# Attention over 4096 context rows: preparation of the next head pair dealt out over all 32 steps of a pair

## The chip, the core and the metric

The kernel runs on one core of one Trainium2 chip. The metric is the device time of one execution in microseconds; the median of three runs counts. The core's engines are TensorE (PE in the profile, its weight loads PEld), VectorE (DVE), ScalarE (ACT), GpSimd (POOL) and the DMA queue of SyncE (SPq). Each works through its own list of instructions in order and waits on semaphores for the others.

## What is computed

A block of three layers on 256 rows of 256 numbers: cross attention over 4096 context rows of 192 numbers (16 heads of 64), causal self attention with one shared key and value head, and a mixture of experts. The change touches the cross attention alone:

```python
q = heads(x @ Wq); k = heads(context @ Wk); v = heads(context @ Wv)   # 16 heads of 64
scores = einsum('bhid,bhjd->bhij', q, k) * scale                       # 256 x 4096 a head
attn = softmax(scores, axis=-1)
out = einsum('bhij,bhjd->bhid', attn, v)
return concat_heads(out) @ Wo + bo                                     # added to x
```

## The kernel before

The 16 heads are worked in 8 pairs. A pair's 4096 context rows are 32 steps t of 128 rows (TILES). In step t TensorE makes the scores of both heads (`scores`, L1075 to L1087, four products into one of two banks), ScalarE the exponentials twice, in float32 (`probs`, L520) and in float16 (`probs_hi`, L527), GpSimd the difference of the two (`probs_lo`, L472), and TensorE weighs the values with both parts, `weigh_hi` two steps and `weigh_lo` four steps behind. In steps 3 and 5 (DVE_HI) VectorE makes `probs_hi` by a cast (L763). The scores of step t wait for `probs_hi` of step t - 2, since there are two banks.

While a pair is weighed, the next one is prepared (`prepare`, L1052 for TensorE, L536 for ScalarE, L669 for VectorE). From the next pair's weights come the queries (L992), the keys in 8 chunks of 512 rows (five products each, L1012), the values in 8 groups of 512 rows (20 products each, L1025), and 32 maximum products (L1039), whose largest scores by query are what the exponentials subtract. Keys and values leave their bank in two parts: ScalarE evicts the high part in float16 (L543, L557), VectorE then makes the remainder from the same bank (L692, L711). VectorE reduces each maximum product (L678); these have two banks, so product j waits for the reduction of j - 2. The weights are split into two float16 parts on VectorE (`split_weights`, L620), the queries likewise (L654), and `stack_queries` (L714) lays the queries out as the scores need them: four copies, and two row copies of the maxima once TensorE's `max_rows` (L1042) has them.

The order is written out by hand. All preparation lies in steps 8 to 31: queries at step 8, keys at 9 to 16, two maximum products a step at 11 to 26, value groups 0 to 5 at steps 17 to 28, group 6 behind step 31 and group 7 in step 1 of the pair itself. Keys and values take turns on two banks. There is one query stack, so its copies wait for the last scores of the old pair, and the next pair's first scores wait for them. At the turn VectorE also takes the output of the old pair (`take_output`, `normalise`, `take_transposed`, `add_output`, L726 to L755); TensorE transposes and projects it at steps 4 and 6.

On the DMA queue `restack` (L346) copies the key parts into `k_st` in four groups of 1024 rows, each once its keys are there and the old pair's scores of these rows are done. The loops run 7 times over one pair; the first 8 steps of pair 0 and the last 24 of pair 7 stand outside and carry no preparation.

Of the kernel before, what the change touches and what calls it, by code (L numbers as in the profile page):

```python
# [77 lines left out]
V_STEPS = (17, 19, 21, 23, 25, 28)  # L78
V_STEPS_FIRST = (17, 18, 19, 21, 24, 27, 28, 30)
# [6 lines left out]
DVE_HI = (3, 5)  # L86
# [12 lines left out]
def build(nc, x, ctx_main, ctx_tail, w_kv, w_q, w_o, bo, w_sq, w_sk, w_sv, w_proj, router_w,  # L99
          router_b, w1, w3, w2, out):  # L100
    with ExitStack() as stack:
# [105 lines left out]
        w_split = sem("w_split")  # L207
        q_ready, q_taken = sem("q_ready"), sem("q_taken")
        q_padded = sem("q_padded")
        kv_ready = sem("kv_ready")  # L210
# [37 lines left out]
        def kv_group(g):  # L248
            return kv_b[g % 2][:, :].rearrange("p (t n) -> p t n", n=HD)
# [10 lines left out]
        def wait_ctx_split(engine, j):  # L260


            engine.wait_ge(ctx_hi_ready, 2 * (j + 1))
            engine.wait_ge(ctx_lo_ready, j + 2)
            if j > 0:
                engine.wait_ge(ctx_pool_lo, j)

# [56 lines left out]
        def _(sp_q):  # L324
# [16 lines left out]
            sp_q.wait_ge(w_split, 2)  # L341
# [35 lines left out]
            with sp_q.Fori(0, PAIRS - 1) as i:  # L377

                def now(value):
                    return sp_q.snap(sp_q.to_reg(value))  # L380

                after_next = now(i + 2)
                split = now(i * 2 + 4)
                parts = [now((i + 1) * CHUNKS + 2 * (g + 1)) for g in range(RESTACKS)]
                former = [now(i * TILES + 8 * (g + 1)) for g in range(RESTACKS)]
                w_o_i = w_o[bass.ds(i, 1), :, :].rearrange("a p d -> (a p) d")
                w_kv_i = w_kv[bass.ds(after_next, 1), :, :].rearrange("a p d -> (a p) d")
                w_q_i = w_q[bass.ds(after_next, 1), :, :, :].rearrange("a p c d -> (a p) c d")
                sp_q.wait_ge(x_added, i + 1)
                sp_q.dma_start(o_raw[:, :], w_o_i).then_inc(o_loaded, 16)  # L390
                sp_q.wait_ge(w_split, split)
                sp_q.dma_start(kv_raw[:, :], w_kv_i).then_inc(kv_loaded, 16)
                sp_q.wait_ge(q_ready, after_next)
                sp_q.dma_start(q_raw[:, :, :], w_q_i).then_inc(q_loaded, 16)
                for g in range(RESTACKS):
                    restack(g, parts[g], former[g])
            sp_q.wait_ge(wo_ready, PAIRS - 1)
            sp_q.dma_start(o_raw[:, :], w_o[PAIRS - 1]).then_inc(o_loaded, 16)
            sp_q.wait_ge(kv_loaded, 16 * (PAIRS + 1))
            sp_q.wait_ge(q_loaded, 16 * (PAIRS + 1))  # L400
# [8 lines left out]
        def _(pool):  # L409
# [14 lines left out]
            const(pool.memset(q_st[:, A2:B2 + 1, :], 0.0))  # L424
# [76 lines left out]
        def _(act):  # L501
# [13 lines left out]
            def step(p, t, first=False, last=False):  # L515
# [5 lines left out]
                if last or (not first and t in DVE_HI):  # L521
                    return
                if not first:
                    act.wait_ge(hi_weighed, p * TILES + t + 1 - PROBS)
                    if t - 1 in DVE_HI:
                        act.wait_ge(hi_ready, p * TILES + t)
# [9 lines left out]
            def prepare(n, t, former=True):  # L536
                if K_STEP <= t < K_STEP + CHUNKS:
                    c = t - K_STEP
                    act.wait_ge(kv_ready, n * (CHUNKS + GROUPS) + c + 1)
                    if former:  # L540
                        act.wait_ge(restacked[c // 2], n * 96)
                        act.wait_ge(max_ready, n * MAXES)
                    act.activation(k_hi[:, tokens(CHUNK * c, CHUNK)], kv_b[c % 2][:, :], ACT.Copy,  # L543
                                   scale=1.0 / W_SCALE).then_inc(k_hi_ready, 1)
                    if not former and c >= POOL_K:
                        copy(c - POOL_K, kv_b[c % 2])
                steps = V_STEPS if former else V_STEPS_FIRST
                if t in steps:
                    values(n, steps.index(t), former)

            def values(n, g, former=True):
                act.wait_ge(kv_ready, n * (CHUNKS + GROUPS) + CHUNKS + g + 1)
                if former:
# [3 lines left out]
                act.activation(v_part(g, HD), kv_group(g), ACT.Copy, scale=1.0 / W_SCALE).then_inc(v_hi_ready, 1)  # L557
                if not former and g < POOL_V:
                    copy(CHUNKS - POOL_K + g, kv_b[g % 2])
# [3 lines left out]
            for t in range(HEAD, TILES):  # L563
                prepare(0, t, False)
# [6 lines left out]
            with act.Fori(0, PAIRS - 1) as i:  # L571
                for t in range(HEAD, TILES):
                    step(i, t)
                    prepare(i + 1, t)
                values(i + 1, GROUPS - 2)
                for t in range(HEAD):
                    step(i + 1, t)
                    if t == 3:
                        values(i + 1, GROUPS - 1)
            for t in range(HEAD, TILES):  # L580
                step(PAIRS - 1, t, last=True)

# [28 lines left out]
        def _(dve):  # L611
# [8 lines left out]
            def split_weights(n, former=True):  # L620
                dve.wait_ge(kv_loaded, n * 16 + 16)
                if former:
                    dve.wait_ge(kv_ready, n * (CHUNKS + GROUPS))
# [751 lines left out]
```

## Time and profile before

| | |
|---|---|
| median of 3 runs | 563.09 us (560.6 to 566.57) |
| the profiled execution, its time | 563.09 us |
| its span from the first to the last instruction | 561.4 us |
| first scores of pair 0 | at 51.76 us |
| seven pairs (last 24 steps of one, first 8 of the next) | 60.66 to 460.40 us |
| last 24 steps of pair 7 | 460.4 to 488.0 us |
| output, self attention and experts | 488.0 to 561.4 us |
| mean granted TensorE clock | 0.979 |

In timeline rows the first number is the start in microseconds from the span's start, the second the duration in microseconds (of several instructions, if xN is over 1); the bracket is the engine's idle time before it and what ended it. Instructions of one engine overlap at their ends, so the cost of one in a row of them is read from start to start. PEclk in a table of windows is the granted clock as a share of 2.4 GHz.

### The profile page before, as it was taken

Reading aid. Unit: us, or ns where it says so; the run is one execution under the profiler, and the core shown is the slowest. Engines: PE = TensorE matmul, PEld = TensorE weight load, DVE = VectorE, ACT = ScalarE, POOL = GpSimd, SP = SyncE. Lnnn points to the kernel's source line nnn. Section 1 sums busy time; section 2 is a strip of 40 time slices with the busy share of each in tenths; the row PEclk is TensorE's granted clock in tenths of the full one; section 3 lists DMA queues with packets and bytes.
Section 4 is the critical chain, followed back from the end, with each engine's and each line's share of the span. In section 5 each row is a group of like instructions: output and inputs, shape, how many; then the busy total and the mean of one; then the engine's idle time right before and its main releaser. Section 6 shows DMA issues by size and latency. Waiting matters only on the chain.

```text
span 561.4 us, 16130 instructions
## 1 busy us (share of the span) xinstructions
PE 510.6 (91%) x5678; PEld 398.8 (71%) x5678; DVE 432.3 (77%) x750; ACT 371.4 (66%) x693; POOL 323.6 (58%) x289
## 2 busy tenths in 40 slices
PE   4887999899989998999899989998999897789997
PEld 4455768776876687668776877687768786675796
DVE  7788488678877886788677868787878759967774
ACT  3565877677777776877777777777777775317511
POOL 7385856684668466856685568566856675400000
PEclk9998999899999998999999999999999989999999
DMA  8948932214221422142214131413131300000000
GB/s 204 229 107 207 262 85 57 60 51 98 56 56 52 98 56 56 37 112 55 57 37 108 39 78 30 95 38 90 41 93 38 90 19 1 2 2 2 1 1 19
DMA packets 25161, 39.56 MB, mean 70 GB/s; under 512 B 4528, under 2 KB 9392, under 8 KB 25136
## 3 DMA queue, kind: packets, MB, share of 16 engines
q1 hardware_dynamic: 25136, 39.23, 28.9%
q8 instruction: 15, 0.25, 0.2%
q14 instruction: 10, 0.08, 0.0%
HBM read 13.79 MB, written 0.26 MB: 25 GB/s over the span
## 4 chain that ended last, share of the span: by engine, by line
PE 72%; DVE 13%; issue 6%; ACT 3%; DMA 3%; SPq 2%; DVEq 0%; POOL 0%; ACTq 0%
PE bank L1012 12%; PE bank L1025 11%; PE bank L1085 9%; PE bank L1039 9%; PE bank L1086 9%; PE bank L1101 8%; PE bank L1111 4%; DMA v<-in_ctx_tail 3%; PE bank L1287 3%; DVE probs_hi L763 2%; DVE q_st L719 2%; DVE max_part L678 2%; ACT probs L520 1%; PE bank L1295 1%; PE bank L1232 1%
## 5 line engine op out<-in xcount | busy, mean ns | idle before, releaser
L472 POOL TENSOR_TENSOR probs_lo<-probs,probs_hi 128x512 f16<-128x512 f32 x244 | 286.7, 1187 | 151.5 <-ACT probs_hi L527 132.3
L520 ACT ACTIVATE probs<-bank 128x512 f32<-128x512 f32 x256 | 153.5, 599 | 92.3 <-PE bank L1086 70.4
L678 DVE TENSOR_REDUCE max_part<-bank 128x1 f32<-128x512 f32 x256 | 166.0, 684 | 16.6 <-PE bank L1039 16.4
L1085 PE MATMUL bank<-q_st,k_st 128*128 128x256 f16 x512 | 128.8, 278 | 23.3 <-DVE q_st L724 17.3
L527 ACT ACTIVATE probs_hi<-bank 128x512 f16<-128x512 f32 x218 | 129.8, 595 | 5.6 <-DVE probs_hi L763 5.6
L1086 PE MATMUL bank<-q_st,k_st 128*128 128x256 f16 x512 | 128.9, 278 | 0.0
L1101 PE MATMUL bank<-v,probs_hi 128*128 128x129 f16 x1024 | 101.5, 222 | 6.3 <-DVE probs_hi L802 6.2
L1101 PEld LDWEIGHTS bank<-v,probs_hi 128*128 128x128 f16 x1024 | 77.3, 99 | 31.9 <-DVE probs_hi L802 9.5
L1039 PE MATMUL bank<-k_hi,q_pad 128*128 128x512 f16 x256 | 94.5, 379 | 1.8 <-DVE max_part L678 1.5
L1085 PEld LDWEIGHTS bank<-q_st,k_st 128*128 128x128 f16 x512 | 50.3, 98 | 31.8 <-DVE q_st L724 15.9
L1111 PE MATMUL bank<-v,probs_lo 128*128 128x65 f16 x1024 | 72.3, 194 | 0.6 <-POOL probs_lo L472 0.4
L692 DVE SCALAR_TENSOR_TENSOR k_lo<-bank,k_hi 128x512 f16<-128x512 f32 x59 | 40.8, 691 | 28.0 <-ACT k_hi L543 27.8
L1086 PEld LDWEIGHTS bank<-q_st,k_st 128*128 128x128 f16 x512 | 50.7, 99 | 15.9
L1025 PE MATMUL bank<-kv_lo,ctx_hi 128*128 128x128 f16 x256 | 57.6, 225 | 0.0
L1025 PE MATMUL bank<-kv_hi,ctx_lo 128*128 128x128 f16 x256 | 57.6, 225 | 0.0
L1025 PE MATMUL bank<-kv_hi,ctx_st 128*128 128x128 f16 x256 | 57.5, 225 | 0.0
L1025 PE MATMUL bank<-kv_hi,ctx_hi 128*128 128x128 f16 x256 | 57.5, 225 | 0.0
L1025 PE MATMUL bank<-kv_lo,ctx_st 128*128 128x128 f16 x256 | 57.4, 224 | 0.0
L1111 PEld LDWEIGHTS bank<-v,probs_lo 128*128 128x128 f16 x1024 | 55.1, 98 | 1.5 <-POOL probs_lo L472 0.5
L557 ACT ACTIVATE v<-bank 128x512 f16<-128x512 f32 x64 | 38.6, 604 | 16.6 <-PE bank L1025 16.6
L711 DVE SCALAR_TENSOR_TENSOR v<-bank,v 128x512 f16<-128x512 f32 x57 | 38.9, 683 | 9.2 <-ACT v L557 8.9
L543 ACT ACTIVATE k_hi<-bank 128x512 f16<-128x512 f32 x64 | 38.2, 597 | 10.9 <-PE bank L1012 6.2
(178 smaller groups left out, 792.6 us busy)
## 6 DMA issues: line engine op xcount, KB each, us to landing
k_st<-k_hi SPq DMA_DIRECT2D x128, 128.0 KB, 2.3
k_st<-k_lo SPq DMA_DIRECT2D x64, 128.0 KB, 2.3
kv_raw<-in_w_kv SPq DMA_DIRECT2D x9, 256.0 KB, 2.7
w_sb<-in_w SPq DMA_DIRECT2D x1, 1280.0 KB, 13.2
q_raw<-in_w_q SPq DMA_DIRECT2D x9, 128.0 KB, 2.5
probs<-in_ctx_main SPq DMA_DIRECT2D x2, 512.0 KB, 7.3
probs<-in_ctx_tail SPq DMA_DIRECT2D x4, 256.0 KB, 9.0
v<-in_ctx_main SPq DMA_DIRECT2D x2, 512.0 KB, 11.9
```

What stands on the lines that cost most here:

```text
L472: pool.tensor_tensor(probs_lo[:, t % PROBS, :], probs[:, t % PROBS, :], probs_hi[:, t % PROBS, :], ALU.subtract).then_inc(lo_ready, 1)
L520: act.activation(probs[:, t % PROBS, :], score_b[t % 2][:, :], ACT.Exp).then_inc(probs_ready, 1)
L527: act.activation(probs_hi[:, t % PROBS, :], score_b[t % 2][:, :], ACT.Exp).then_inc(hi_ready, 1)
L678: dve.tensor_reduce(max_part[:, j % 4, j // 4:j // 4 + 1], banks[j % len(banks)][:, :], AX_X, ALU.max).then_inc(max_taken, 1)
L692: dve.scalar_tensor_tensor(k_lo[:, sl], kv_b[c % 2][:, :], 1.0 / W_SCALE, k_hi[:, sl], ALU.mult, ALU.subtract).then_inc(k_lo_ready, 1)
L1012: ins = pe.matmul(kv_b[c % 2][:, :], w[:, at:at + P], data[:, tokens(CHUNK * c, CHUNK)], start=(s == 0), stop=(s == 4))
L1025: ins = pe.matmul(kv_b[g % 2][:, j * P:(j + 1) * P], data[:, tokens(P * (GROUP * g + j), P)], w[:, at:at + P], start=(s == 0), stop=(s == 4))
L1039: pe.matmul(banks[j % len(banks)][:, :], q_pad[:, a, h * P:(h + 1) * P], k_hi[:, tokens(CHUNK * c, CHUNK)], start=True, stop=True).then_in ...
L1085: pe.matmul(o, k_st[:, one, sl], q_st[:, one, :], start=True, stop=False)
L1086: ins = pe.matmul(o, k_st[:, two, sl], q_st[:, two, :], start=False, stop=True)
L1101: ins = pe.matmul(out_b[a][:, h * O_COLS:(h + 1) * O_COLS], probs_hi[:, t % PROBS, at:at + P], v[:, t, a, 0:O_COLS], start=(t == 0 and h = ...
L1111: ins = pe.matmul(out_b[a][:, h * O_COLS + HD:(h + 1) * O_COLS], probs_lo[:, t % PROBS, at:at + P], v[:, t, a, HD:O_COLS], start=False, st ...
```

## The change

The preparation of pair n + 1 is dealt out over all 32 steps of pair n. Key chunks come at steps 2, 4, ... 16, value groups 0 to 5 at 13, 16, 19, 22, 25 and 29, groups 6 and 7 at steps 1 and 9 of the pair itself. The 32 maximum products lie in steps 4 to 27, mostly one a step, and all stand ahead of the weighing. Keys use the first of the two banks only, values the second only; VectorE makes each remainder one step behind its eviction. The queries of the pair after next are multiplied at step 31 and split at step 0. There are two query stacks in turn, so that four of the six copies are made at step 7 and only the two row copies at step 30. The weights of keys and of values are split apart from each other (steps 20 and 10). The output is taken at step 3, normalised at step 4, transposed at 5, projected at 6. ScalarE makes all `probs_hi`, VectorE's casts go. The first 8 steps of pair 0 now carry preparation, those of pair 7 no longer; the loops run 3 times over two pairs, and one pair stands behind them.

The core of the diff. Constants, buffers, banks and the DMA queue:

```diff
-V_STEPS = (17, 19, 21, 23, 25, 28)
-V_STEPS_FIRST = (17, 18, 19, 21, 24, 27, 28, 30)
+V_STEPS = (13, 16, 19, 22, 25, 29)
+LATE_V_STEPS = (1, 9)
+KEY_STEPS = (2, 4, 6, 8, 10, 12, 14, 16)
+MAX_COUNTS = {4: 1, 5: 2, 6: 1, 7: 2, 8: 1, 9: 1, 10: 1, 11: 1, 12: 1, 13: 2, 14: 1, 15: 1, 16: 1, 17: 2, 18: 1,
+              19: 2, 20: 2, 21: 1, 22: 2, 23: 2, 24: 1, 25: 1, 26: 1, 27: 1}
+V_SPLIT_STEP, SPLIT_STEP, M4_LATE, ROWS_LATE, NEXT_Q_STEP = 10, 20, 28, 30, 31
+V_STEPS_FIRST = (17, 18, 19, 21, 24, 27, 28)
-DVE_HI = (3, 5)
...
-        q_st = sb("q_st", [P, 4, N], F16)
+        q_both = sb("q_both", [P, 2, 4, N], F16)
...
+        def k_bank(c, former):
+            return kv_b[0] if former else kv_b[c % 2]
+        def v_bank(g, former):
+            return kv_b[1] if former else kv_b[g % 2]
...
+                    sp_q.wait_ge(wk_split, split)
+                    sp_q.wait_ge(wv_split, split)
+                    sp_q.dma_start(kv_raw[:, :], w_kv_p).then_inc(kv_loaded, 16)
```

VectorE (`pair_start` are steps 0 to 7; the last loop is steps 8 to 31):

```diff
+            def split_weights(n, at, done, former_sem):
+                sl = slice(at, at + 2 * P)
+                dve.tensor_scalar(kv_hi[:, sl], kv_raw[:, sl], W_SCALE, None, ALU.mult).then_inc(done, 1)
+                dve.scalar_tensor_tensor(kv_lo[:, sl], kv_raw[:, sl], W_SCALE, kv_hi[:, sl],
...
+            def prepare(n, odd, t, more=True):
+                if t - 1 in KEY_STEPS:
+                    keys(n, KEY_STEPS.index(t - 1))
+                if t - 1 in V_STEPS:
+                    values(n, V_STEPS.index(t - 1))
+                for j in max_places(t):
+                    part_max(n, j)
+                if t == SPLIT_STEP and more:
+                    split_weights(n + 1, 0, wk_split, k_ready)
+                if t == M4_LATE:
+                    maxima(n)
+                if t == ROWS_LATE:
+                    stack_rows(n, odd)
...
+            def pair_start(p, odd, t, more=True):
+                n = p + 1
+                if t == 0 and more:
+                    split_queries(n)
+                late_values(p, t)
+                if t == 3:
+                    take_output(p - 1)
+                if t == 4:
+                    normalise(p)
+                if more:
+                    prepare(n, 1 - odd, t)
+                if t == 5:
+                    take_transposed(p, kv_b[1])
+                if t == 7:
+                    add_output(p)
+                    if more:
+                        dve.wait_ge(scores_ready, p * TILES)
+                        stack_queries(n, 1 - odd)
...
+            split_weights(1, 0, wk_split, k_ready)
             dve.wait_ge(consts, QK_CONSTS)
-            stack_queries(0, False)
+            stack_queries(0, 0)
+            stack_rows(0, 0)
...
+                for t in range(HEAD, TILES):
+                    late_values(p, t)
+                    if t == V_SPLIT_STEP:
+                        split_weights(p + 1, 2 * P, wv_split, v_ready)
+                    prepare(p + 1, 1 - odd, t, more)
```

TensorE (the first lines are of `keys`):

```diff
+                    if c == 0:
+                        pe.wait_ge(q_taken, n * 2 + 2)
+                    else:
+                        pe.wait_ge(k_lo_ready, n * CHUNKS + c)
...
+            def prepare(n, t, more=True):
+                for j in max_places(t):
+                    max_scores(n, j)
+                if t in KEY_STEPS:
+                    keys(n, KEY_STEPS.index(t))
+                if t in V_STEPS:
+                    values(n, V_STEPS.index(t))
+                if t == ROWS_LATE:
+                    max_rows(n)
+                if t == NEXT_Q_STEP and more:
+                    queries(n + 1)
...
+            def pair_start(p, odd, t, more=True):
+                scores(p, odd, t)
...
+                if t == 5:
+                    wait_values(GROUPS - 1, p)
+                    transpose_output(p, kv_b[1])
+                if t == 6:
+                    project_output(p)
+                late_values(p, t)
+                if more:
+                    prepare(p + 1, t)
+                if t == 3:
+                    weigh_hi(p, 0)
+                if t >= 3:
+                    weigh_hi(p, t - HI_LAG)
+                if t >= LO_LAG:
+                    weigh_lo(p, t - LO_LAG)
```

## Rows read from the trace of the kernel before

**Rows 1.** Part 1 of the page: busy time of each engine.
```profile
PE 510.6 (91%) x5678; PEld 398.8 (71%) x5678; DVE 432.3 (77%) x750; ACT 371.4 (66%) x693; POOL 323.6 (58%) x289
```

**Rows 2.** Windows of the first two of the seven pairs, and of the last steps.
```profile
60.66:117.99 57.33, 54.29 (x632) 42.89 (x631) 43.48 (x71) 42.51 (x79) 37.14 (x34) 0.97 0.35 91
117.99:174.26 56.27, 52.71 (x631) 41.41 (x632) 45.38 (x73) 42.60 (x79) 37.76 (x33) 1.00 0.27 65
...
460.40:488.00 27.60, 21.24 (x298) 17.03 (x296) 25.97 (x36) 14.55 (x25) 16.99 (x14) 1.00 0.01 2
```
The columns are the window and its length, then busy time (and instructions) of PE, PEld, DVE, ACT and POOL, the granted clock, the DMA share and GB/s.

**Rows 3.** Timeline of TensorE: starts of neighbouring steps, and of a maximum product.
```profile
298.63 0.38 PE L1039 MATMUL bank<-k_hi,q_pad 128*128 128x512 f16 x1
...
298.85 0.27 PE L1085 MATMUL bank<-q_st,k_st 128*128 128x256 f16 x1
...
465.28 0.27 PE L1085 MATMUL bank<-q_st,k_st 128*128 128x256 f16 x1
...
466.07 0.27 PE L1085 MATMUL bank<-q_st,k_st 128*128 128x256 f16 x1
```

**Rows 4.** The chain that ended last: start, duration, what.
```profile
80.11 1.12 PE bank L1025 x20
...
121.79 1.08 PE bank L1012 x5
...
171.82 0.86 PE bank L1131 x4
```

**Rows 5.** Timeline of the turn of a pair: the query stack and the next scores.
```profile
331.09 0.49 DVE L718 COPY q_st<-q_nat 64x512 f16<-64x512 f16 x1 [1.38 <-PE bank L1086]
...
334.13 0.42 DVE L723 CAST q_st<-bank 1x256 f16<-1x256 f32 x1
334.58 0.41 DVE L724 CAST q_st<-bank 1x256 f16<-1x256 f32 x1
...
335.05 0.28 PE L1085 MATMUL bank<-q_st,k_st 128*128 128x256 f16 x1 [2.15 <-DVE q_st L724]
```

**Rows 6.** Windows before and behind that turn.
```profile
308.85:332.00 23.15, 23.15 (x335) 20.10 (x333) 18.34 (x32) 19.09 (x36) 15.58 (x14) 1.00 0.15 36
...
336.00:339.50 3.50, 3.50 (x33) 3.20 (x31) 2.57 (x5) 1.84 (x4) 2.45 (x2) 0.52 0.01 1
```

**Rows 7.** Timeline of VectorE and ScalarE: remainder, reductions, an eviction.
```profile
308.30 0.69 DVE L692 SCALAR_TENSOR_TENSOR k_lo<-bank,k_hi 128x512 f16<-128x512 f32 x1 [0.41 <-ACT k_hi L543]
308.91 1.28 DVE L678 TENSOR_REDUCE max_part<-bank 128x1 f32<-128x512 f32 x2
...
332.47 0.60 ACT L557 ACTIVATE v<-bank 128x512 f16<-128x512 f32 x1 [0.19 <-PE bank L1025]
```

**Rows 8.** Timeline of GpSimd in a heavy step, and of taking the output.
```profile
298.51 1.16 POOL L472 TENSOR_TENSOR probs_lo<-probs,probs_hi 128x512 f16<-128x512 f32 x1 [1.14 <-ACT probs_hi L527]
...
336.87 0.76 DVE L731 COPY o_parts<-bank 128x258 f32<-128x258 f32 x2 [1.15 <-PE bank L1111]
...
338.49 1.33 DVE L743 TENSOR_TENSOR o_norm<-o_both,inv_sum 128x128 f32<-128x128 f32 x2
```

**Rows 9.** Single lines: duration in ns, shortest/median/longest, first and last start.
```profile
L624 DVE TENSOR_SCALAR kv_hi<-kv_raw x8: 417/1076/2101, 9.6 to 402.1; 128x512 f16<-128x512 f32 x8
L626 DVE SCALAR_TENSOR_TENSOR kv_lo<-kv_raw,kv_hi x8: 693/1528/1533, 11.8 to 403.0; 128x512 f16<-128x512 f32 x8
L718 DVE COPY q_st<-q_nat x8: 285/493/494, 47.9 to 444.7; 64x512 f16<-64x512 f16 x8
L743 DVE TENSOR_TENSOR o_norm<-o_both,inv_sum x16: 277/1126/1239, 109.8 to 491.0; 128x128 f32<-128x128 f32 x16
```

**Rows 10.** Timeline of the start of pair 0 and its end of light steps.
```profile
48.02 2.37 POOL L464 TENSOR_TENSOR v<-probs,v 128x512 f16<-128x512 f32 x2 [1.27 <-ACT probs L534]
...
51.76 0.27 PE L1085 MATMUL bank<-q_st,k_st 128*128 128x256 f16 x1 [2.20 <-DVE q_st L724]
...
60.50 1.10 PE L992 MATMUL bank<-xt,q_raw 128*128 128x256 f32 x4
```

More of the change, by code:

```diff
@@ L266, in wait_ctx_split, with max_places @@
                 engine.wait_ge(ctx_pool_lo, j)
+        def max_places(t):
+            first = sum(n for step, n in MAX_COUNTS.items() if step < t)
+            return range(first, first + MAX_COUNTS.get(t, 0))
         def max_banks(former):
@@ L520, in step @@
                 act.activation(probs[:, t % PROBS, :], score_b[t % 2][:, :], ACT.Exp).then_inc(probs_ready, 1)
-                if last or (not first and t in DVE_HI):
+                if last:
                     return
@@ L534, in copy, with keys @@
                 act.activation(copy_buffer(m), psum[:, :], ACT.Copy, scale=1.0 / W_SCALE).then_inc(copied, 1)
[L536 to L549, printed above, removed]
+            def keys(n, c, former=True):
+                act.wait_ge(k_ready, n * CHUNKS + c + 1)
+                if former:
+                    act.wait_ge(restacked[c // 2], n * 96)
+                    act.wait_ge(max_ready, n * MAXES)
+                psum = k_bank(c, former)
+                act.activation(k_hi[:, tokens(CHUNK * c, CHUNK)], psum[:, :], ACT.Copy,
+                               scale=1.0 / W_SCALE).then_inc(k_hi_ready, 1)
+                if not former and c >= POOL_K:
+                    copy(c - POOL_K, psum)
             def values(n, g, former=True):
-                act.wait_ge(kv_ready, n * (CHUNKS + GROUPS) + CHUNKS + g + 1)
-                if former:
+                act.wait_ge(v_ready, n * GROUPS + g + 1)
+                if g == GROUPS - 1:
+                    act.wait_ge(hi_weighed, n * TILES + 1)
+                elif former:
                     act.wait_ge(lo_weighed, (n - 1) * TILES + GROUP * (g + 1))
@@ L570, in _ @@
                 step(0, t, True)
[L571 to L579, printed above, removed]
+                prepare(1, t)
+            with act.Fori(0, (PAIRS - 2) // 2) as i:
+                for odd in range(2):
+                    pair_end(i * 2 + odd)
+            pair_end(PAIRS - 2, False)
             for t in range(HEAD, TILES):
                 step(PAIRS - 1, t, last=True)
+                late_values(PAIRS - 1, t)
             def take_queries(c, psum, made):
@@ L654, in split_queries @@
             def split_queries(n, former=True):
+                psum = q_bank(former)
                 dve.wait_ge(q_ready, n + 1)
@@ new lines, in pair_end @@
+            def pair_end(p, odd, more=True):
+                for t in range(HEAD, TILES):
+                    scores(p, odd, t)
+                    late_values(p, t)
+                    prepare(p + 1, t, more)
+                    weigh_hi(p, t - HI_LAG)
+                    weigh_lo(p, t - LO_LAG)
+                for t in range(HEAD):
+                    pair_start(p + 1, 1 - odd, t, more)
+            with pe.Fori(0, (PAIRS - 2) // 2) as i:
+                for odd in range(2):
+                    pair_end(i * 2 + odd, odd)
```

365 lines of the change are left out of this document (184 added, 181 removed).

## Prediction

> **What bounds the kernel now.** I read the busy shares first, then busy time by pair, then the timeline of one pair, and last the spread of single instructions. The page puts TensorE at 91% [rows 1]. The windows show seven equal pairs between 60.66 and 460.40 us, 399.7 us or 57.1 each, then 27.6 us for the last 24 steps and 73.4 us of other stages that the change doesn't touch [rows 2]. ScalarE is busy for 42.6 us of a pair, GpSimd for 37.5, VectorE for 45.
>
> TensorE's own work in a pair, priced by starts of neighbouring instructions: a bare step (four scores products, four high and four low weighing products) takes 0.79; a key chunk 1.08, a value group 1.12, a maximum product 0.22 [rows 3, 4]. So 32 x 0.79 + 8 x 1.08 + 8 x 1.12 + 32 x 0.215 = 49.8; queries (0.9 without the tail of the last product [rows 10]), projection (0.9 [rows 4]), output transposes and row products (0.4 together) make 52.0. A pair takes 57.1, so 5.1 us of it is loss. The timeline shows where: not in steps 8 to 31, where TensorE is busy 23.15 of 23.15 us [rows 6], but at the turn of the pair. The four copies of the query stack start at 331.09, when the last scores have read the old stack; two row copies end at 334.99; the next scores start at 335.05 after 2.15 us of idle time [rows 5]. Then 336.0 to 339.5 runs at 0.52 of the full clock, 1.2 instead of 2.4 GHz nearly throughout [rows 6]. A pair at clock 1.00 takes 56.27, one at 0.97 57.33 [rows 2], so this costs 1.1 more in five of the seven. The remainder (some 2 us) is waiting in the eight light steps 0 to 7, which have nearly no preparation to fill gaps with.
>
> **The change part by part.** TensorE's products stay the same; they are dealt out anew. Per pair:
>
> *Second query stack.* Four copies move to step 7, only the two row copies stay at the turn (step 30, before the scores that need them). The 2.15 us wait goes, and the clock fall behind it. What is late next is worked out below.
>
> *Two more exponentials on ScalarE* (VectorE's casts go): ScalarE idles 14 us a pair [rows 2] and takes no longer per step than TensorE, so nothing; VectorE is freed of two casts.
>
> *Single banks for keys and for values.* A chain from one chunk to the next: ScalarE starts 0.19 after the products, takes 0.60, VectorE's remainder 0.69 [rows 7], with hand-overs 1.6 us. Between chunks TensorE has one whole step, the rest of its own and the next scores, 2.0 at least. Hidden, as long as VectorE is at most 0.4 late.
>
> *SP's queue.* The restacking copies of a pair now stand behind the value split of step 10. They are needed by step 0 of the next pair, over 20 steps later: nothing.
>
> *VectorE in order.* This is what matters. A reduction costs 0.61 back to back, as does a remainder [rows 7]. Maximum products have two banks, so each waits for the reduction two before it; whatever stands on VectorE ahead of that reduction stalls TensorE. Steps 3 to 23 put 34 us of VectorE work against 37 of TensorE. I walked the queues step by step, from T = 0 at the first scores of a pair. The uncertain prices are VectorE's operations between SBUF tensors, which wait for GpSimd. GpSimd's 1.16 us subtraction [rows 8] runs back to back at the turn now. The stack's four copies take 3.04 there, from 331.09 to 334.13 [rows 5]; one copy at its fastest 0.28 [rows 9], two of the four are half as large, so four about 1.0. Normalising takes 2.2, from the end of the output's copies at 337.63 to 339.82 [rows 8], at shortest 1.4 with 0.28 for each of its two products [rows 9]. A weight split's two operations are 1.11 at their shortest and 2.6 at their median [rows 9]; half a split 0.55 to 2.9 (each of the two waiting for a whole subtraction). GpSimd will be busy 37 of 56 us, two thirds, so I take values between: stack 2.2, normalising 1.7, half a split 1.3.
>
> The Trainium skill, "SBUF — State Buffer", section "SBUF: two separate sides", says that VectorE and GpSimd take a shared port pair as an exclusive lock held for a whole instruction. The trace agrees: the same operation takes 0.42 or 2.10 us [rows 9]. By that rule at its worst every copy, product and half split would wait, which is the second rival below; by the shortest times of the rows none would, the third.
>
> The walk. *Steps 0 to 7:* the last low weighing of the old pair ends at T = 3.3, the output is taken at 4.25 (behind a value remainder) to 5.0, the first key remainder follows to 5.9, normalising to 7.6, one reduction to 8.2, the second key remainder to 8.8, two reductions to 10.0, the transposed output is copied by 10.4. TensorE needs 0.9 for step 0 (scores and three late weighings), 1.9 for step 1 (value group), 1.6 for step 2 (key chunk), 0.9, 2.1 (maximum product, key chunk) and 1.4 for steps 3 to 5, then 0.4 for scores, and waits 0.1 for the output's copies: it reaches the projection at 9.4 and waits 1.0. This stage ends at 14.1 instead of 13.0. *Steps 8 to 12:* VectorE does a key remainder, two reductions, the output addition and the stack (13.4 to 18.0), then a reduction to 18.6, a key remainder to 19.2, a reduction to 19.8, a value remainder to 20.4, the value split to 21.7, step 10's reduction to 22.3, a key remainder to 22.9. TensorE comes to step 12's maximum product at 22.2 and waits for 22.4, to the key chunk at 22.7 and waits for 23.1: 0.6, and 0.2 at steps 8 and 10 each. *Steps 17 to 24*, counted from the end of step 19's value products: ScalarE's eviction ends at 0.8, VectorE's remainder at 1.45, step 20's two reductions at 2.65, the key split at 3.95, step 21's reduction at 4.6. TensorE has 0.3 of step 19, 1.2 and 1.0 of steps 20 and 21, 0.2 of waiting and 0.7 of step 22, and stands at that step's second maximum product at 3.4: it waits 1.25. Three waits of 0.2 come at steps 18, 21 and 24. *Steps 25 to 31:* none; VectorE has little there.
>
> Sum of waits: 1.1 + 1.0 + 1.9 = 4.0. A pair takes 52.0 + 4.0 = 56.0 instead of 57.1. So most of what is won at the turn is given back in waits for reductions.
>
> **The ends.** The start: VectorE's key split for pair 1 (0.55 to 2.9) is queued ahead of the first stack, whose row copies release the first scores at 51.76 after 2.20 idle [rows 10]. GpSimd's last two subtractions there end at 50.39 [rows 10]; behind the split the two copies that wait for them now no longer do: net +0.6. Pair 0 has no output of a former pair: its steps 0 to 7 take 10.9 instead of 14.1, with later steps nearly as above: 51.7. The last pair's light steps have no preparation: GpSimd's eight subtractions (9.3) and the projection chain give 10.5. Its 24 steps are bound by VectorE (26.0 of 27.6 busy [rows 2]); one value remainder goes in: 28.2.
>
> First scores to the end of the steps: before 488.0 - 51.76 = 436.2. After: 51.7 + 6 x 56.0 + 10.5 + 28.2 = 426.4, and 0.6 later in starting: 9.2 less. The profiled execution had a span of 561.4 and a time of 563.09, which is also the median of the runs: 563.1 - 9.2 = 553.9, **554 us**.
>
> *Bounds.* With all copies at their shortest, waits fall to 2.3 a pair: 54.3, in all 543 us. With the stack at 3.04, normalising at 2.2 and each half split 1.0 over my value, 59.5 a pair: 6.7 pairs' worth of 3.5 is 23 more, 577 us.
>
> **Rivals.** *TensorE's clock falls in every pair.* Against: in the last 24 steps, with waits of 0.5 to 0.9 in every second step, it stays at 1.00 [rows 2]; my largest wait is 1.3. For: the fall at the turn came after 2.15 us idle, in five of seven pairs, so the border may be near. Price 1.1 a pair [rows 2]: 554 + 7 = 561 us, no change.
>
> *VectorE and GpSimd block each other (the other side).* Place: the key split of step 20, the value split of step 10 and the stack of step 7, each with TensorE's maximum products behind it. For: at the median a split takes more than twice its shortest time now [rows 9]; against: it does so beside a GpSimd without a gap, which here has 19 us of pause. Each us that these take beyond my values comes nearly whole onto TensorE. From 2.2 us a pair on (58.2) the kernel is slower by over 1%; at 59.5 it takes 577 us.
>
> *GpSimd is hardly ever in the way.* 54.3 a pair, 543 us. For: the shortest times are seen, each, in some pair or at the start [rows 9]; against: only where GpSimd stands still.
>
> *The spread does nothing*, as the light steps are held by GpSimd anyway: eight subtractions take 9.3 us, and the light steps take 11.7 now. Against: GpSimd has pauses of 1.14 us between subtractions in the heavy steps [rows 8], and the order holds it to four steps behind. It adds nothing to the others.
>
> **How the numbers follow.** Forecast, 548 to 559: 0.45. GpSimd hardly in the way, below 548: 0.14. Clock falls, or blocking in part, 559 to 569: 0.21. Blocking, slower than 569: 0.20. About 1% (5.6 us) is what a measurement of this kernel can tell from no change. Faster by more (below 557.5) are the second case and most of the first, 0.53; within 1%, 0.27; slower, 0.20. A range from 541 to 571 leaves out some 0.02 below and 0.17 above; the forecast's own range is 548 to 559.
>
> **What would show it.** Right: no wait for the stack at the turn, the next scores follow the last low weighing; waits of TensorE for reductions (not for scores or evictions) at steps 8 to 12 and, longest, at step 22; about 1 us before the projection; clock at 1.00 through the pairs; 56 us from pair to pair. The forecast is wrong if half splits take over 2 us beside GpSimd, if the clock falls at the projection or at step 22, or if VectorE has no queue at step 10, in which case a pair comes to 54.

## The result, and the profile after

The changed kernel takes 572.48 us (median of 7 runs, 570.35 to 575.72) where the kernel before took 563.09 in the same number of runs: 1.0152 of the time before, 95% interval 1.0102 to 1.0202. Forecast were 554 us, 541 to 571. The profiled execution took 575.72 us with a span of 574.0. Cut at the first scores of each pair, the spans go as follows (the forecast's column is its own sum; its last 24 steps, 28.2 us up to 488.0, are 29.5 when cut as here):

| stretch, us | before | forecast | after |
|---|---|---|---|
| up to the first scores | 51.8 | 52.4 | 54.2 |
| pair 0 | 54.6 | 51.7 | 53.6 |
| pairs 1 to 6 | 342.4 | 336.0 | 352.6 |
| pair 7, light steps | 11.1 | 10.5 | 10.7 |
| pair 7, 24 steps | 29.5 | 29.5 | 29.7 |
| output, self attention, experts | 72.1 | 72.1 | 73.2 |
| span | 561.4 | 552.2 | 574.0 |

So 16.6 of the 21.8 us that the forecast missed lie in pairs 1 to 6. Page and windows of the changed kernel (columns as in [rows 1, 2]):

```profile
PE 509.8 (89%) x5678; PEld 386.1 (67%) x5678; DVE 414.1 (72%) x752; ACT 376.1 (66%) x707; POOL 320.0 (56%) x289
```

```profile
107.77:165.97 58.20, 53.91 (x635) 40.61 (x633) 42.86 (x72) 43.35 (x81) 36.87 (x33) 1.00 0.27 65
165.97:227.27 61.30, 54.95 (x636) 41.27 (x633) 41.45 (x72) 43.29 (x81) 36.86 (x33) 0.97 0.26 62
227.27:285.45 58.18, 53.89 (x636) 40.60 (x633) 42.82 (x72) 43.34 (x81) 36.86 (x33) 1.00 0.27 65
285.45:346.49 61.04, 55.08 (x636) 41.36 (x633) 41.45 (x72) 43.28 (x81) 36.86 (x33) 0.97 0.26 62
346.49:404.69 58.20, 53.92 (x636) 40.60 (x634) 42.84 (x72) 43.34 (x81) 36.88 (x33) 1.00 0.26 64
404.69:460.39 55.70, 53.06 (x631) 39.97 (x629) 40.94 (x70) 42.86 (x81) 36.28 (x33) 1.00 0.26 60
```

VectorE has 18 us less to do, GpSimd and TensorE about what they had, and no engine is nearer to its limit than before. Two things are to be seen. A pair takes 58.2 us, not 56.0. And two of the six take 3 us more, each the pair in which a turn of the two-pair loop begins; the others are called undisturbed below. What TensorE waits for in one of the 58.2 us pairs (timeline, the rows with a wait of 0.2 us or more):

```profile
236.41 0.41 PE L1215 MATMUL bank<-ident,o_norm 128*128 128x128 f32 x2 [0.84 <-DVE o_norm L807]
239.12 1.13 PE L1224 MATMUL bank<-o_raw,o_norm_t 128*128 128x256 f32 x4 [1.02 <-DVE o_norm_t L813]
251.30 0.39 PE L1131 MATMUL bank<-k_hi,q_pad 128*128 128x512 f16 x1 [0.25 <-DVE max_part L725]
251.90 0.39 PE L1102 MATMUL bank<-ctx_hi,kv_hi 128*128 128x512 f16 x1 [0.21 <-DVE k_lo L733]
271.79 0.39 PE L1131 MATMUL bank<-k_hi,q_pad 128*128 128x512 f16 x1 [1.89 <-DVE max_part L725]
...
285.45 0.27 PE L1180 MATMUL bank<-q_both,k_st 128*128 128x256 f16 x1
```

Together 4.21 us, all for VectorE. The last row is the turn: the next pair's scores follow with no wait, where 2.15 us stood [rows 5], and the clock stays at 1.00. In VectorE's and GpSimd's timelines of that pair the late operations stand like this:

```profile
233.91 2.36 DVE L807 TENSOR_TENSOR o_norm<-o_both,inv_sum 128x128 f32<-128x128 f32 x2
...
268.97 0.82 DVE L673 TENSOR_SCALAR kv_hi<-kv_raw 128x256 f16<-128x256 f32 x1
269.83 1.31 DVE L675 SCALAR_TENSOR_TENSOR kv_lo<-kv_raw,kv_hi 128x256 f16<-128x256 f32 x1
271.06 1.87 DVE L725 TENSOR_REDUCE max_part<-bank 128x1 f32<-128x512 f32 x3
```

```profile
233.80 2.32 POOL L499 TENSOR_TENSOR probs_lo<-probs,probs_hi 128x512 f16<-128x512 f32 x2 [0.60 <-ACT probs_hi L552]
```

Each of the two normalising products lasts about as long as one GpSimd subtraction, 1.18 us beside 1.16. The key split (the rows of `kv_hi` and `kv_lo`) takes 2.1 us, the reduction behind it starts at 271.06, and the maximum product at 271.79 comes only after it. The two longer pairs hold, at the first instruction of a loop turn, a wait that no engine ends:

```profile
184.35 0.39 PE L1180 MATMUL bank<-q_both,k_st 128*128 128x256 f16 x1 [2.60 <-issue]
...
303.43 0.39 PE L1180 MATMUL bank<-q_both,k_st 128*128 128x256 f16 x1 [2.21 <-issue]
```

Behind both, TensorE runs at half clock for some 2.7 us; the first of them:

```profile
184.35:187.00 2.65, 2.65 (x9) 1.30 (x10) 0.69 (x1) 1.09 (x2) 0.26 (x1) 0.50 0.18 56
```

The page lists instruction loading as a DMA queue (packets, MB, share). The kernel before:

```profile
q8 instruction: 15, 0.25, 0.2%
```

The changed kernel:

```profile
q8 instruction: 50, 0.82, 0.6%
```

Before, no such packet was moved from 180 to 420 us; after, 24 in that stretch.

### The profile page after: what moved, and what is told of

It is laid out like the page before. It is cut to its first block, busy times and chain, and to the rows that moved or that the text cites. A ratio compares the mean times of both kernels' runs of the same rounds, so it can differ in the third digit from the quotient of the medians.

```text
span 574.0 us, 15799 instructions
## 1 busy us (share of the span) xinstructions
PE 509.8 (89%) x5678; PEld 386.1 (67%) x5678; DVE 414.1 (72%) x752; ACT 376.1 (66%) x707; POOL 320.0 (56%) x289
## 4 chain that ended last, share of the span: by engine, by line
PE 60%; DVE 17%; issue 12%; ACT 4%; DMA 3%; SPq 1%; DVEq 1%; POOL 1%; ACTq 0%; POOLq 0%
PE bank L1117 11%; PE bank L1102 9%; DVE max_part L725 7%; PE bank L1196 7%; PE bank L1131 7%; PE bank L1180 6%; PE bank L1181 6%; PE bank L1206 3%; DMA v<-in_ctx_tail 3%; PE bank L1400 3%; PE bank L1224 1%; PE bank L1408 1%; PE bank L1345 1%; DVE k_lo L733 1%; ACT k_hi L567 1%
## 5 line engine op out<-in xcount | busy, mean ns | idle before, releaser
L499 POOL TENSOR_TENSOR probs_lo<-probs,probs_hi 128x512 f16<-128x512 f32 x244 | 282.9, 1170 | 165.2 <-ACT probs_hi L552 146.1
L552 ACT ACTIVATE probs_hi<-bank 128x512 f16<-128x512 f32 x232 | 138.0, 595 | 0.0
L1180 PE MATMUL bank<-q_both,k_st 128*128 128x256 f16 x512 | 127.0, 275 | 6.2 <-issue 4.8
L1181 PE MATMUL bank<-q_both,k_st 128*128 128x256 f16 x512 | 127.3, 275 | 0.0
L1196 PE MATMUL bank<-v,probs_hi 128*128 128x129 f16 x1024 | 99.9, 220 | 6.4 <-DVE probs_hi L886 5.6
L1131 PE MATMUL bank<-k_hi,q_pad 128*128 128x512 f16 x256 | 87.8, 383 | 15.5 <-DVE max_part L725 14.1
L1196 PEld LDWEIGHTS bank<-v,probs_hi 128*128 128x128 f16 x1024 | 75.4, 98 | 37.8 <-DVE probs_hi L886 8.5
L1180 PEld LDWEIGHTS bank<-q_both,k_st 128*128 128x128 f16 x512 | 49.8, 97 | 11.6 <-issue 6.6
L1117 PE MATMUL bank<-kv_hi,ctx_st 128*128 128x128 f16 x256 | 56.1, 219 | 0.0
L1117 PE MATMUL bank<-kv_hi,ctx_lo 128*128 128x128 f16 x256 | 56.1, 219 | 0.0
L1117 PE MATMUL bank<-kv_lo,ctx_hi 128*128 128x128 f16 x256 | 56.1, 219 | 0.0
L1181 PEld LDWEIGHTS bank<-q_both,k_st 128*128 128x128 f16 x512 | 50.1, 98 | 3.9
```

What stands on the lines that cost most here:

```text
L499: pool.tensor_tensor(probs_lo[:, t % PROBS, :], probs[:, t % PROBS, :], probs_hi[:, t % PROBS, :], ALU.subtract).then_inc(lo_ready, 1)
L552: act.activation(probs_hi[:, t % PROBS, :], score_b[t % 2][:, :], ACT.Exp).then_inc(hi_ready, 1)
L1117: ins = pe.matmul(v_bank(g, former)[:, j * P:(j + 1) * P], data[:, tokens(P * (GROUP * g + j), P)], w[:, at:at + P], start=(s == 0), stop= ...
L1131: pe.matmul(banks[j % len(banks)][:, :], q_pad[:, a, h * P:(h + 1) * P], k_hi[:, tokens(CHUNK * c, CHUNK)], start=True, stop=True).then_in ...
L1180: pe.matmul(o, k_st[:, one, sl], q_stack(odd)[:, one, :], start=True, stop=False)
L1181: ins = pe.matmul(o, k_st[:, two, sl], q_stack(odd)[:, two, :], start=False, stop=True)
```

## The experiments

Three theories. *Order and length*: VectorE's operations in its own memory grow to the length of GpSimd's subtractions, and what stands behind them in VectorE's order holds TensorE. *Turning back*: TensorE stops where its two-pair loop branches back. *Start*: the new order ahead of the first scores costs time. Ratios are to the kernel before, run on the same chip; the changed kernel's is 1.0152.

**E1, the kernel before, TensorE's loop over two pairs.**

```diff
-            with pe.Fori(0, PAIRS - 1) as i:
+            def pair(i):
...
+            with pe.Fori(0, (PAIRS - 2) // 2) as k:
+                for odd in range(2):
+                    pair(k * 2 + odd)
+            pair(PAIRS - 2)
```

> The kernel before, whose TensorE loop of 7 turns over one pair is written as 3 turns over two pairs and one pair behind them; the instructions and their order are the same. If the longer loop body is what stops TensorE where the loop turns back (2.60 and 2.21 us in the changed kernel, 3.1 us a turn with the half clock behind), two such stops of 2 to 3 us appear, where the second and the third turn begin, and the time rises from 563 to about 569 (567 to 571). If the stop comes from something else that the change made (a late buffer, the other engines' longer loops), no stop appears and the time stays within 2 us of 563.

568.69 us, ratio 1.0146 (1.0071 to 1.0221). The stops appear in its timeline, at the second and the third turn, and nowhere else:

```profile
172.44 0.28 PE L1085 MATMUL bank<-q_st,k_st 128*128 128x256 f16 x1 [2.54 <-issue]
...
290.65 0.28 PE L1085 MATMUL bank<-q_st,k_st 128*128 128x256 f16 x1 [3.20 <-issue]
```

Instruction loading rises from 0.25 to 0.80 MB with the same work done in the same order. Nothing else of the change is in this kernel, so the loop over two pairs costs 0.7 to 2.2% by itself.

**E2, the changed kernel, TensorE's loop written out.**

```diff
-            with pe.Fori(0, (PAIRS - 2) // 2) as i:
-                for odd in range(2):
-                    pair_end(i * 2 + odd, odd)
+            for p in range(PAIRS - 2):
+                pair_end(p, p % 2)
```

> The changed kernel, with TensorE's loop written out (no branch back); the other engines keep their loops of two pairs. If TensorE's own branch back costs the 2.60 and 2.21 us and the clock behind them, both stops go, all seven pairs take 58.2 us, and the time falls by 6 us, from 572.5 to about 566.5 (565 to 568). If the stop is fetching new instructions as such, a kernel written out stops in every pair, and the time rises. If it is another engine's loop, nothing changes.

563.71 us, ratio 1.0039 (1.0007 to 1.0071): 1.1% or 6 us less than the changed kernel. No stop is left and pairs 1 to 5 are alike, at clock 1.00; the first two:

```profile
106.89:165.14 58.25, 53.94 (x635) 40.55 (x633) 42.91 (x72) 43.35 (x81) 36.81 (x33) 1.00 0.27 65
165.14:223.47 58.33, 54.02 (x635) 40.55 (x633) 42.99 (x72) 43.27 (x81) 36.81 (x33) 1.00 0.26 64
```

It still loads 0.74 MB of instructions, straight ahead, and does not stop for them. So it is not the amount loaded that costs, but a load that TensorE has to wait for at the branch back: in all twelve stops of the kernels that have them (the changed one, E1, and E3 to E6 below) TensorE goes on 1.6 to 1.7 us after an instruction packet of 16 KB has come in, whether the stop lasts 2.2 us or 3.2. In the changed kernel such packets run from 181.35 to 182.68 and from 300.85 to 301.80, and TensorE goes on at 184.35 and 303.43. The other engines' loops over two pairs, still there, cost nothing that the trace shows.

**E3, the changed kernel, key split at step 29.**

```diff
-V_SPLIT_STEP, SPLIT_STEP, M4_LATE, ROWS_LATE, NEXT_Q_STEP = 10, 20, 28, 30, 31
+V_SPLIT_STEP, SPLIT_STEP, M4_LATE, ROWS_LATE, NEXT_Q_STEP = 10, 29, 28, 30, 31
```

> The changed kernel, with the split of the next key weights on VectorE moved from step 20, ahead of two maxima, to step 29, behind the last maximum. If the split ahead of them, made 2.1 us long by the waits for GpSimd, holds the second maximum product of step 22, the wait of 1.9 us there goes in 6 pairs and in the first one: 7 x 1.9 = 13 us off, from 572.5 to about 559.5 (558 to 562). If VectorE is short of time as a whole at steps 13 to 24, a wait of 1 us or more turns up at the product of steps 23 or 24 instead, and less than 6 us come off. If the late split holds the stacking of the rows at step 30, a new wait appears at the first scores of each pair and the time does not fall.

560.19 us, ratio 0.9973 (0.9939 to 1.0007), 1.8% or 10 us less than the changed kernel. The undisturbed pair takes 56.14 instead of 58.20, and the waits for `max_part` fall from 14.1 us in 14 places to the last of these lines (us in total, places, longest); the wait at the projection, above it, stays:

```profile
PE bank L1224 <- DVE o_norm_t L813: 5.9, 6, 1.0
...
PE bank L1131 <- DVE max_part L725: 2.4, 8, 0.8
```

At step 29 the split takes 2.5 us (1.21 and 1.26), longer than at step 20, and nothing waits for it. So it was its place, not VectorE's total, that cost 2 us a pair. The gain is 10 us and not the 13 that were worked out, but within the range.

**E4, the changed kernel, output copy ahead of step 5's remainder and maxima.**

```diff
-                if more:
-                    prepare(n, 1 - odd, t)
                 if t == 5:
                     take_transposed(p, kv_b[1])
+                if more:
+                    prepare(n, 1 - odd, t)
```

> The changed kernel, with the copy of the transposed output at step 5 put ahead of the key remainder and of the two maxima of that step on VectorE. TensorE waits 1.02 us for it at step 6 now. If the maxima ahead of it are the cause, that wait falls to 0.3 or less, and 7 x 0.7 = 5 us come off, from 572.5 to about 567.5 (566 to 570). If the late normalising is the whole cause (the copy's own wait, 0.84 us at the transposes, stays), the maxima only come later, the wait moves on to the maximum products of steps 6 and 7, and the time stays within 2 us.

565.23 us, ratio 1.0069 (1.0037 to 1.0101), 0.8% or 5 us less than the changed kernel. The wait at the projection is gone from the list, a pair takes 56.9, and the 0.84 at the transposes is as before: as the first theory has it.

**E5, the changed kernel, GpSimd's subtraction on 32 of 512 columns.**

```diff
-                pool.tensor_tensor(probs_lo[:, t % PROBS, :], probs[:, t % PROBS, :], probs_hi[:, t % PROBS, :],
+                c = 2 * N if first else 32
+                pool.tensor_tensor(probs_lo[:, t % PROBS, 0:c], probs[:, t % PROBS, 0:c], probs_hi[:, t % PROBS, 0:c],
```

> The changed kernel, with GpSimd's subtraction of the probabilities (512 columns, about 1.2 us each) cut to 32 columns in every step behind the first pair's first eight; the other columns of the remainders keep old values, so this kernel leaves that work out, and the waits between the engines stay. If VectorE's operations that only read and write its memory are held up by GpSimd's subtraction at the same time, they get short: the two products of the normalising fall from 2.36 to about 1.2 us or less together, the key split from 2.1 to about 1.1, the copies of the stack from 1.95 to about 1.0; the wait at the transposes (0.84) goes, the one at the projection falls below 1.02, and the one at the second maximum product of step 22 falls from 1.9 to about 0.9: 2 us a pair, 14 us off, from about 571 to 557 (553 to 561). If these operations are long by themselves, every one keeps its time and the kernel stays within 3 us of 571.

543.52 us, ratio 0.9639 (0.9583 to 0.9695): 29 us less than the changed kernel, twice what was expected. Three operations of VectorE over the whole run, shortest/median/longest in ns, first in the changed kernel, then here (its lines are one further down). The third is VectorE's share of the subtraction, every second of the last 24 steps:

```profile
L675 DVE SCALAR_TENSOR_TENSOR kv_lo<-kv_raw,kv_hi x16: 424/1259/1310, 10.2 to 426.7; 128x256 f16<-128x256 f32 x16
L807 DVE TENSOR_TENSOR o_norm<-o_both,inv_sum x16: 278/1191/1242, 114.4 to 502.5; 128x128 f32<-128x128 f32 x16
L890 DVE TENSOR_TENSOR probs_lo<-probs,probs_hi x12: 1526/1526/1532, 473.9 to 499.1; 128x512 f16<-128x512 f32 x12
```

```profile
L676 DVE SCALAR_TENSOR_TENSOR kv_lo<-kv_raw,kv_hi x16: 424/426/1222, 10.2 to 404.1; 128x256 f16<-128x256 f32 x16
L808 DVE TENSOR_TENSOR o_norm<-o_both,inv_sum x16: 283/291/351, 109.5 to 471.4; 128x128 f32<-128x128 f32 x16
L891 DVE TENSOR_TENSOR probs_lo<-probs,probs_hi x12: 691/693/693, 450.0 to 468.7; 128x512 f16<-128x512 f32 x12
```

The medians fall to a third, to a quarter and to less than half. Operations that read a PSUM bank keep their time (a remainder 0.69 us in both). The undisturbed pair takes 54.60: the wait at the transposes goes, and the one at step 22 falls to 0.47, since a split that meets no subtraction takes 0.7 us and not the 1.1 that was expected. Not expected at all were 7 us in the last 24 steps (22.4 instead of 29.7). There TensorE had waited 0.49 us in every second step for a cast that stands behind VectorE's 1.53 us subtraction; the subtraction gets short, while the casts keep their time (414 and 426 ns at the median). The Trainium skill, "SBUF — State Buffer", section "SBUF: two separate sides", tells of an exclusive lock on ports that VectorE and GpSimd share, held for a whole instruction; the 1.19 and 0.29 us of the same product agree with it.

**E6, the changed kernel, start reordered.** On VectorE `split_weights(1, 0, ...)` moves behind `stack_rows(0, 0)`; on TensorE:

```diff
-            queries(1)
             for t in range(HEAD):
                 scores(0, 0, t, True)
+                if t == 1:
+                    queries(1)
```

> The changed kernel, with two things of the start put back to where the kernel before had them: on VectorE the split of the second pair's key weights comes behind the stacking of the first queries, on TensorE the second pair's queries come behind the scores of step 1 instead of ahead of step 0. If these two set the start, the first scores come at 52.6 us instead of 54.15 and the time falls by 1.5 us, from about 571 to 569.5 (568.5 to 570.5); the 2.25 us wait for GpSimd at the queries goes. If the queries wait for the same thing a step later, the gain is nothing.

574.15 us, ratio 1.0191 (1.0142 to 1.0240): it can't be told from the changed kernel. The first scores come at 52.55 instead of 54.15, but this moment lies anywhere from 49.4 to 54.2 in the profiles here, so that the 52.6 that was expected is chance. The time from `neg_max`, VectorE's last work on the maxima (at 49.44 in the changed kernel), to the first scores varies less: it is 4.7 us in the five kernels with the new order, 3.9 in the four with the old one, and 4.0 in E6, E7 and E8. So the new order costs 0.8 us and the edit takes 0.7 of it back; in the time of this run that doesn't show. The 2.25 us wait for GpSimd at the queries goes, but it did not set the start. What released the first scores of the changed kernel was the second row copy on VectorE:

```profile
54.15 0.37 PE L1180 MATMUL bank<-q_both,k_st 128*128 128x256 f16 x1 [0.84 <-DVE q_both L788]
```

**E7, the edits of E2, E3, E4 and E6 together.**

> The changed kernel with four edits at once: TensorE's loop written out, the key split at step 29, the output copy first in step 5, the start of the run before this one. If the stops stand one behind the other on TensorE's path, the gains add: about 571 less 6.5 (branch back), 10.5 (key split), 5 (copy) and 1.5 (start), about 547 (545 to 550), 0.974 of the kernel before. If a common limit lies below (VectorE's or GpSimd's total time, 293 and 283 us of busy time), the sum is not reached and the time stays above 553.

545.22 us, ratio 0.9701 (0.9659 to 0.9744). The gains add: the undisturbed 58.20 less 2.06 (E3) and 1.27 (E4) would be 54.9, and a pair takes 55.0, of which 0.83 is the transposes' wait. No stop is left.

**E8, E7 with the transposes at step 6, the projection at 7, normalising behind step 4's remainder and maximum.**

```diff
-                if t == 4:
-                    normalise(p)
-                if t == 5:
+                if t == 6:
                     take_transposed(p, kv_b[1])
                 if more:
                     prepare(n, 1 - odd, t)
+                if t == 4:
+                    normalise(p)
```

> The kernel of four edits, and the output's transposes moved from step 5 to step 6, its projection from 6 to 7, and the normalising on VectorE behind the remainder and the maximum of step 4. If the wait of 0.84 us at the transposes is only a matter of the place (VectorE's normalising ends 0.84 us after TensorE wants it, and TensorE has other work), it goes in 7 pairs: 6 us less, about 541 (539 to 544). If VectorE is then late for the maxima of steps 5 to 7 or for the late value remainder of step 9, the wait turns up there and the time stays at 547 or above.

543.01 us, ratio 0.9652 (0.9612 to 0.9691), which overlaps that of E7. The wait at the transposes goes, but a pair only falls to 54.7, since a maximum product now waits behind the normalising:

```profile
223.04 0.39 PE L1131 MATMUL bank<-k_hi,q_pad 128*128 128x512 f16 x1 [0.70 <-DVE max_part L725]
```

**E9, the kernel before with the second query stack alone.** Its copies come at step 28 (in the changed kernel at step 7), its rows at step 30; the loops of TensorE and VectorE are written out.

```diff
-                stack_queries(i + 1)
+                    if t == COPY_STEP:
+                        stack_queries(i + 1)
+                    if t == ROWS_STEP + 1:
+                        stack_rows(i + 1)
...
+            def stack_rows(n):
+                q_st = q_both[:, n % 2, :, :]
```

> The kernel before with one part of the change alone: two query stacks in turn, whose four copies VectorE makes at step 28 and whose two row copies it makes at step 30; the preparation stays in steps 8 to 31, with its two maxima a step, its shared banks and its shared splits. The loops of TensorE and VectorE are written out, so that nothing turns back over two pairs. If the turn's loss (2.15 us of idle time for the stack and the half clock behind) is removed by the second stack alone, every pair falls from 57.1 to about 54.2, and the time from 563 to about 543 (540 to 547): the spreading of the preparation, with VectorE's waits, then costs what the changed kernel lost. If the light steps 0 to 7 are held by something else (GpSimd's eight subtractions, 9.3 us, and the chain of the output), which the stop at the turn only hid, the pair falls to 55.5 to 56.5 only, and the time to 551 to 559. If VectorE, full in steps 8 to 26, then makes the copies too late, the wait for the stack stays.

541.53 us, ratio 0.9639 (0.9603 to 0.9674). A pair takes 54.5 at clock 1.00. Its waits of 0.2 us or more:

```profile
266.53 0.27 PE L1095 MATMUL bank<-q_both,k_st 128*128 128x256 f16 x1 [0.39 <-DVE q_both L729]
270.84 0.28 PE L1095 MATMUL bank<-q_both,k_st 128*128 128x256 f16 x1 [0.36 <-ACT probs_hi L528]
272.30 0.44 PE L1131 MATMUL bank<-ident,o_norm 128*128 128x128 f32 x2 [0.85 <-DVE o_norm L748]
```

The four copies take 3.9 us at step 28 (260.89 to 264.80), and hold TensorE for nothing but the 0.39. TensorE shows no stop at the loop turns of the kernel before, so writing these out is not where the gain is from. The one part of the change that takes the turn's loss away is worth 3.6%; all the rest of it, as it stands, lost that and 1.5% more. Even with all the edits of E8 the whole change (0.9652) can't be told from the second stack alone (0.9639).

**E10, E9 with transposes and their copy at step 5 instead of 4.**

> The kernel of the run before (second stack alone, 54.5 us a pair), with the output's transposes on TensorE and the copy of them on VectorE moved from step 4 to step 5. TensorE waits 0.86 us for the normalising there, in 7 places. If that wait is only one of place, it goes, a pair takes 53.6, and the time falls from 541.5 by 6 us to about 535.5 (534 to 538), 0.954 of the kernel before. If the projection at step 6 then waits for the copy, or the light steps are held by GpSimd's eight subtractions (9.3 us), the wait turns up at the projection or at the next scores, and the time stays at 540 or above.

550.70 us, ratio 0.9798 (0.9761 to 0.9835), 9 us slower than E9. TensorE no longer waits at the transposes, but for a cast and for the copy, which both stand behind the normalising on VectorE:

```profile
277.30 0.28 PE L1096 MATMUL bank<-q_both,k_st 128*128 128x256 f16 x1 [0.84 <-DVE probs_hi L768]
280.33 0.92 PE L1142 MATMUL bank<-o_raw,o_norm_t 128*128 128x256 f32 x3 [1.42 <-DVE o_norm_t L754]
```

The first of these waits is for the cast of step 3; ahead of the copy now stands the cast of step 5, 1.29 us long. The wait was not one of place but of VectorE's order, and the rival expectation came true.

## Why the prediction was wrong

Three terms of the sum failed. VectorE's operations in its own memory were priced by GpSimd's busy share, and two of the three proved longer (normalising 2.9 us for 1.7, the key split 2.1 for 1.3). The turn of the two-pair loop was put at nothing, and two turns cost 5.9 us. TensorE's own work was put at 52.0 us a pair and was 54.0. The gain at the turn of the pair came as forecast, but these took more than it won.

*The turn*: right. No wait for the stack, clock at 1.00 behind it, and E9 shows that the second stack alone brings it.

*TensorE's own work, 52.0 a pair*: too low. In the trace a pair is 58.18 less 4.21 of waits, 54.0; in E9 54.46 less 1.60, 52.9. By its starts, listed waits taken out, a scores product takes 0.119 us in the changed kernel and 0.114 in E9, a maximum product 0.237 and 0.215: 128 x 0.005 + 32 x 0.022 = 1.3 us more, which looks like hand-overs too short to be listed; the weighing products take 0.3 less. The forecast had five waits of 0.2 and one of 0.1 for them; so 0.9 us of the miss is here. In E9 it lies in the bare steps: 32 of them take 26.2 us, and 32 x 0.79 = 25.3, from one step of the last 24 [rows 3], were forecast. The "some 2 us" of waiting in the light steps, by which the forecast explained the kernel before, were in part this: the listed waits there are 0.9 us (0.36, 0.42 and 0.10 in the pair from 219.97 us on).

*Normalising, taken at 1.7*: mis-sized. It took 2.9 (233.40 to 236.27), above the upper bound of 2.2, as both products met a subtraction (in E5, with short subtractions, each takes 0.29). That is the 0.84 at the transposes, where the walk had none. The wait at the projection, 1.02, was forecast as 1.0; E4 shows that it came from the maxima ahead of the copy.

*Half split, taken at 1.3*: mis-sized for the keys. It took 2.1, within the bounds of 0.55 to 2.9, and the wait at step 22 is 1.89 instead of 1.25. E3 removes it by place, E5 most of it by length. The walk had both the place and the releaser, and half splits over 2 us were the first of the prediction's own signs of being wrong.

*Stack at step 7, taken at 2.2*: 1.95; step 12's waits 0.46, forecast as 0.6. Right: only 7 of the run's 32 copies took over 0.8 us.

So 56.0 + 0.9 (own work) + 0.84 (transposes) + 0.64 (step 22) - 0.14 (step 12) = 58.2. That is the rival "VectorE and GpSimd block each other", at the very 58.2 that it named as the point from which the kernel is slower; it had a chance of 0.20. That the number is the same is in part luck, as of the 2.2 us above the forecast only 1.5 are VectorE's. The argument against it, that GpSimd would have 19 us of pause in a pair, took the share of time in which GpSimd is busy for the share of operations that meet it. By the medians (1259 and 1191 ns, where 424 and 278 are the shortest) the second half of a split and the normalising meet a subtraction more often than not, and the stack's copies at step 7 seldom, while at step 28 in E9 four of them take 3.9 us: it depends on the place. The upper bound's three terms (0.84, 0.5 and 2.0) come to 3.3 us a pair and not 3.5, which changes little.

*The loops*: missing altogether, 5.9 of the 16.6 us in pairs 1 to 6 (61.30 and 61.04 against 58.2). The change's last words, three turns over two pairs, were quoted and not priced. Rows 2 would have told how large a turn is: 631 products and 631 weight loads in a pair. The Trainium skill, "Advanced Engine Details and Errata", section "ISA Cache", gives TensorE 128 KB for instructions, in lines of 16 KB or 256 instructions. By that, an estimate: 1262 instructions of one pair are 79 KB and stay, those of two pairs 158 KB do not, and every turn back finds its first line gone. The packets agree (0.82 MB in 50), and so do E1, E2 and the packet that ends shortly before each stop does.

*The ends*: the start was 2.4 us later in the profile. Of this the new order makes 0.8, and 0.6 was forecast (E6); the rest lies ahead of `neg_max` and varies from execution to execution. Pair 0 took 53.6 instead of 51.7; the wait at step 22, 1.9 instead of 1.25, is in it too, and what else made it longer stays open. The last pair's light steps, 10.7, and its 24 steps were right. The stages behind them are 1.1 us longer than before, and vary by 2.5 between the profiles here.

*The clock*: the rival of a fall in every pair did not come true; 1.00 stands in the windows of pairs 1, 3, 5 and 6, with the 1.89 us wait in each that has a key split. One such wait in E4 was followed by a fall all the same (58.35 us for that pair instead of 56.9).

## What to carry to other kernels

Before an order is dealt out anew, do the smallest part that removes the listed wait: here the second buffer alone won 3.6%, and the rest gave it all back, in VectorE's order and in the loop turns. Where the rows show that an operation grows beside another engine's, price it at its long time, not at an average over the other's busy share, unless its place in the step is known to be free; and put it where nothing is queued behind it. When a loop body grows, count the busiest engine's instructions in it, and look at the instruction queue in the page of the profile.

## What was not expected of the hardware

TensorE's branch back over two pairs stops it for 2.2 to 3.2 us in every kernel here that has one, with no engine to wait for, and each stop ends 1.6 to 1.7 us after a packet of instructions has come in. Neither the loop over one pair nor a kernel that runs straight on stops so, though the latter loads 0.74 MB of instructions as well. Behind nine of the twelve stops the clock stood at 1.2 GHz for a while; behind three (2.54 us in E1, 2.58 in E3, 2.28 in E4) it stayed at 1.00. Nor is it sure behind shorter waits: after 2.15 us at the old turn it fell in five pairs of seven, after 1.89 us at step 22 in one of 24, in E4.
